# Mixing all 512 own tokens in one pass, one state at a time, in a two-role state-space, attention and feed-forward kernel

**Profiler page.** One profiled execution on the slowest core, in us unless ns is written; L12 is line 12 of the kernel. 1 busy time (PEld: TensorE's weight loads), 2 busy tenths in 40 slices (PEclk: granted clock), 3 DMA queues, 4 the chain that ended last, 5 costly groups with the idle time before them and its releaser, 6 DMA issues. The chain is left out here.

```text
span 202.1 us, 2284 instructions; the slowest of 8 cores (189.2 to 202.1 us)
## 1 busy us (share of the span) xinstructions
PE 155.0 (77%) x646; PEld 104.6 (52%) x646; DVE 133.7 (66%) x283; ACT 132.3 (65%) x248; POOL 91.9 (45%) x54
## 2 busy tenths in 40 slices
PE   4899996952285344776889549879896989899993
PEld 4434642640163222652354235344586979698992
DVE  0040036679999999967999959999854814556430
ACT  2151677699999988873257405374558779797951
POOL 1009992059997894985866443544412000000000
PEclk9979995576559655559999975799999999999999
DMA  4997000000000000000000000000000000000001
GB/s 57 304 308 258 3 0 0 5 0 0 0 2 0 0 6 0 2 3 0 0 0 0 0 0 0 2 3 2 0 0 0 3 0 0 0 3 0 0 3 58
DMA packets 1976, 5.17 MB, mean 26 GB/s; under 512 B 227, under 2 KB 867, under 8 KB 1956
## 3 DMA queue, kind: packets, MB, share of 16 engines
q1 hardware_dynamic: 1956, 4.92, 8.2%
HBM read 4.66 MB, written 0.26 MB: 24 GB/s over the span
## 5 line engine op out<-in xcount | busy, mean ns | idle before, releaser
L555 POOL TENSOR_TENSOR U<-U,cs 128x1024 f32<-128x1024 f32 x16 | 37.7, 2360 | 25.6 <-DVE U L970 16.6
L547 POOL TENSOR_TENSOR EP<-EP,one_role 128x1024 f32<-128x1024 f32 x14 | 32.7, 2371 | 14.6 <-ACT EP L706 14.6
L1258 PE MATMUL PS<-U,M 128*128 128x512 f32 x64 | 32.7, 641 | 0.2 <-issue 0.2
L1258 PE MATMUL PS<-front_rounded,pick 96*128 96x256 f32 x64 | 21.4, 431 | 10.6 <-ACT cs L730 8.4
L625 ACT ACT_TABLE_LOAD x19 | 24.4, 1283 | 7.8 <-issue 4.9
L720 ACT ACTIVATE A<-front,a_neg 128x256 f32<-128x256 f32 x64 | 26.9, 498 | 3.2 <-DVE U L970 3.2
L730 ACT ACTIVATE cs<-PS 128x512 f32<-128x512 f32 x16 | 9.5, 592 | 24.5 <-PE PS L1258 22.4
L1258 PEld LDWEIGHTS PS<-front_rounded,pick 96*128 96x128 f32 x64 | 14.0, 249 | 21.6 <-issue 20.7
L1258 PE MATMUL PS<-fa,WH 128*128 128x256 f32 x160 | 22.9, 291 | 1.6 <-DVE fa_t L1044 1.1
L1258 PE MATMUL PS<-front,M 128*128 128x256 f32 (+2 forms) x32 | 14.7, 577 | 10.5 <-ACT front L670 5.0
L970 DVE TENSOR_TENSOR_SCAN U<-A,state,PS 128x256 f32<-128x256 f32 x32 | 21.3, 726 | 2.1 <-issue 1.9
(11 more groups left out here) (115 smaller groups left out, 219.7 us busy)
## 6 DMA issues: line engine op xcount, KB each, us to landing
U<-fmats SPq DMA_DIRECT2D x4, 640.0 KB, 10.5
M<-mats SPq DMA_DIRECT2D x1, 704.0 KB, 12.6
M<-mats SPq DMA_DIRECT2D x1, 360.0 KB, 6.8
x_extra<-extra SPq DMA_DIRECT2D x1, 256.0 KB, 4.6
x_own<-own SPq DMA_DIRECT2D x1, 256.0 KB, 4.6
outT<-EP SPq DMA_DIRECT2D x2, 128.0 KB, 1.8
w_in<-w_x SPq DMA_DIRECT2D x1, 128.0 KB, 4.4
t_rep<-rep SPq DMA_DIRECT2D x1, 128.0 KB, 12.0
```

The costliest lines, as they stand in the source:

```text
L547: ended(pool.tensor_tensor(EP[:, n % NE, :, :], EP[:, n % NE, :, :], FP.dx[:, :, :], ALU.mult), "P")
L555: ended(pool.tensor_tensor(u, u, c, ALU.mult), h)
L1258: return te.matmul(out, w, x, start=start, stop=stop, **kw)
```

**Old kernel.**

| what | value |
|---|---|
| time before, median of 3 | 204.84 us (203.2 to 207.3) |
| span of the profiled execution (slowest core, core 3) | 202.1 us |
| odd cores 1, 3, 5, 7 | 199.4, 202.1, 201.0, 200.3 us |
| even cores 0, 2, 4, 6 | 189.2, 189.2, 194.2, 193.5 us |
| core 3 busy: PE, VectorE (DVE), ScalarE (ACT), GpSimd (POOL) | 155.0, 133.7, 132.3, 91.9 us |
| core 3, 60 to 80 us: PE, DVE, ACT, POOL busy | 9.19, 19.88, 17.91, 15.57 us |
| core 3, 160 to 200 us: PE, DVE, ACT, POOL busy | 36.68, 17.75, 31.36, 0.00 us |

**Task.**

```python
# 1. selective state-space mixing: inner width 256 (2 tiles of 128), 16 states, causal convolution of 4 taps
xb, z = split(xn @ W_in); xc = silu(causal_conv4(xb) + conv_b)
dr, B, C = split(xc @ W_xproj)                     # 8, 16, 16
dl = softplus(dr @ W_dt + b_dt)
h[t] = exp(dl * A) * h[t-1] + dl * B[t] * xc[t]    # per channel and state
y = (sum over states of h * C) + D_param * xc
x = x + (y * silu(z)) @ W_out
# 2. feed-forward, ternary weights with scales, hidden width 512
h = silu(x @ w1 * s1) * (x @ w2 * s2)
h = gelu(h @ h1 * sh1); h = gelu(h @ h2 * sh2); x = x + h @ w3 * s3
# 3. attention over heads; it reaches only the first 16 tokens of every sequence
# 4. the feed-forward of 2 again, same weights
```

**Change tried.** Halves A and B are mixed in one pass X over all 512 tokens, state by state: scans of 512 elements, one u of 1,024 for both channel tiles, no keep. The last state is scanned and multiplied in halves (scanh, gh, both on VectorE) so that the halves can be finished apart. Front M is 512 tokens wide and front N is gone. The input products alternate between two PSUM pairs. The sums of A and B have a bank each. All 16 V are on GpSimd (two were on VectorE). Two of the loads (the identity and the columns) go on ScalarE's queue, all others stay on SyncE's. The odd program, which was split in a near and a far part, is one piece. All orders are new: in the odd program X.u0 and X.u1 stand ahead of P.acc0, and every step of the feed-forward stands behind the last step of the mixing.

```diff
-NP = NS // 2
+LAST = NS - 1
-WARM = 8
+WARM = 2
 SECOND dve, from the first u:
-A.u0 P.acc0 C.some P.acc1 A.scan0 P.acc2 A.u1 P.acc3 P.acc4 A.scan1 P.acc5 P.acc6 P.V7 A.keep1 A.keep0 A.u2 N.bdr P.acc7 ...
+X.u0 X.u1 P.acc0 X.scan0 P.acc1 X.scan1 P.acc3 P.acc2 X.u2 P.acc4 X.scan2 P.acc5 X.u3 P.acc6 X.scan3 X.u4 X.scan4 P.acc7 X.u5
+...
+X.u11 P.acc15 X.scan11 X.u12 X.scan12 X.u13 X.scan13 X.u14 X.scan14 X.u15 A.scanh B.scanh B.gh A.gh B.y0 B.y1 A.y0 A.y1 A.yz
+B.yz A.res B.res A.fn0 A.fh0 A.fx0 B.fn0 B.fh0 B.fx0 ...
 SECOND pool:
+P.pad P.zero M.hist C.wh0 C.wl0 C.wh1 C.wh2 C.wh3 C.wl2 C.wl1 C.wl3 P.V0 P.V1 P.V3 P.V2 P.V4 X.g0 P.V5 P.V6 X.g1 X.g2 P.V7 P.V8
+X.g3 X.g4 P.V9 P.V10 X.g5 P.V11 X.g6 X.g7 P.V12 P.V14 P.V13 X.g8 P.V15 X.g9 X.g10 X.g11 X.g12 X.g13 X.g14 A.ob B.ob
...
-        FM = Front(N2, x_own[:, :], (6, 7), True, own_mr, own_mc, for_own, for_own_r)
-        FN = Front(N2, None, (6, 7), True, own_mr, own_mc, for_own, for_own_r)
+        FM = Front(H, x_own[:, :], (6, 7), True, own_mr, own_mc, for_own, for_own_r)
...
-            sp.dma_start(M[:, 0:P], mats[:, 0:P]).then_inc(ident_in, 16)
-            sp.dma_start(C[:, :], cols).then_inc(cols_in, 16)
+            act.dma_start(M[:, 0:P], mats[:, 0:P]).then_inc(ident_in, 16)
+            act.dma_start(C[:, :], cols).then_inc(cols_in, 16)
...
-                    for d, to in enumerate((FIRST_INPUT, b)):
-                        ended(dve.tensor_tensor(to, dx[:, d, :].unsqueeze(1).broadcast_to([P, 2, N2]), b, ALU.mult), h)
+                    ended(dve.tensor_tensor(inputs(n), FM.dx[:, :, :], bank(b_bank(n)).unsqueeze(1).broadcast_to([P, DT, H]), ALU.mult), "X")
...
-                    for d, inputs in enumerate((FIRST_INPUT, b)):
-                        for s in range(2):
-                            before = carried[:, p, d, s:s + 1] if h == "B" else 0.0 if R.first else state[:, p, d, s:s + 1]
-                            ended(dve.tensor_tensor_scan(U[:, g % NU, d, s, :], A[:, g % NA, d, s, :], inputs[:, s, :], before,
-                                                         ALU.mult, ALU.add), h)
+                    for d in range(DT):
+                        ended(dve.tensor_tensor_scan(U[:, n % NU, d, :], A[:, n % NA, d, :], inputs(n)[:, d, :], before(n, d),
+                                                     ALU.mult, ALU.add), "X")
...
-                def keep(h, p):
+                def gh(h, _):
+                    n, X = LAST, MIX[h]
+                    dve.wait_ge(*V.after("A.scanh"))
+                    dve.wait_ge(*V.after("B.scanh"))
+                    u = U[:, n % NU, :, X.part]
+                    ended(dve.tensor_tensor(u, u, cs[:, n % 2, X.part].unsqueeze(1).broadcast_to([P, DT, N2]), ALU.mult), h)
```

More of the change, by code:

```diff
@@ L59 @@
     "pe": """
[L60 to L63, removed]
@@ new lines @@
+S.vp3 X.B11 X.sum9 S.h0 X.C11 X.B12 S.h3 S.h2 X.sum10 X.C12 X.B13 X.sum11 S.hh0 X.C13 X.B14 X.sum12 S.hh3 S.hh2 X.C14 X.B15
+X.sum13 S.dn0 X.C15 T.co T.vo X.sum14 T.ci T.vi B.sum A.sum T.q T.k T.v T.kk T.vv T.ck B.out T.vk A.out T.vit T.qq0 B.fm0 T.cq0
+A.fm0 T.rep A.fv0 B.fv0 T.vq0 T.logit0 B.vp0 B.vp1 B.gp0 B.gp1 T.pt0 A.gp0 B.vp2 B.vp3 B.gp2 A.gp1 T.att0 B.gp3 A.vp0 A.vp1
+T.qq1 T.cq1 T.vq1 A.vp3 A.gp3 A.vp2 A.gp2 T.logit1 B.h0 A.h0 T.pt1 A.h3 B.h3 T.att1 B.h2 T.qq2 A.h2 T.cq2 B.hh0 T.vq2 A.hh0
@@ L85 @@
[L85 to L88, removed]
@@ L108 @@
[L108 to L111, removed]
+C.taps P.cent M.cent P.var M.var P.px0 P.px1 M.px1 P.xp M.pz1 M.px0 P.dt1 P.dt0 M.pz0 M.xp P.B0 P.B1 M.dt0 X.C0 X.B1 X.B0 M.dt1
@@ new lines @@
+C.count P.B2 X.C1 X.B2 P.B3 X.C2 X.B3 P.B5 P.B4 P.B6 X.C3 X.B4 P.B7 X.sum0 P.B8 X.sum1 X.C4 X.B5 X.sum2 X.C5 X.B6 P.B9 P.B10
+X.C6 X.B7 X.sum3 X.C7 X.B8 P.B11 X.sum4 P.B12 X.C8 X.B9 X.sum5 P.B13 X.sum6 X.C9 X.B10 X.sum7 X.B11 X.C10 P.B14 P.B15 X.sum8
+X.C11 X.B12 X.sum9 X.B13 X.C12 X.sum10 X.B14 X.C13 X.sum11 X.sum12 X.C14 X.B15 X.sum13 X.C15 X.sum14 B.sum A.sum A.out B.out
+A.fm0 B.fm0 A.fv0 B.fv0 A.gp0 A.vp0 A.gp1 A.vp1 B.gp1 B.vp1 B.vp0 A.gp3 A.vp3 B.gp0 B.vp3 B.gp3 A.gp2 A.vp2 B.gp2 B.vp2 A.h0
@@ L122 @@
+A.gg4 A.gg7 B.gg4 B.gg5 B.gg7 A.gg6 B.gg6
 """,
     "dve": """
[L124 to L127, removed]
@@ L398, in hybrid_kernel @@
         x_in = {"M": own_in, "P": extra_in, "S": extra_in}
-        SEVERAL = {"pe": {}, "act": {"E": DT, "dec": 2 * DT}, "dve": {"acc": DT, "u": DT, "scan": 2 * DT}, "pool": {"hist": DC - 1}}
+        SEVERAL = {"pe": {}, "act": {"E": DT, "dec": DT}, "dve": {"acc": DT, "scan": DT, "scanh": DT}, "pool": {"hist": DC - 1}}
         class Role:
@@ L414, in hybrid_kernel, with by_role @@
         ROLES = Role(True), Role(False)
-        for name in ("A.fres1", "B.fres1"):
-            assert ROLES[0].V.after(name) == ROLES[1].V.after(name)
-        def by_role(e, k, common, first, near, second):
+        def by_role(e, k, common, first, second):
             e.wait_ge(role_in, 16)
@@ L422, in by_role @@
             common()
-            e.br_eq(is_first, 0, on_true=f"near_{k}", on_false=f"__if_{k}_true")
-            with nc.body(f"near_{k}", valid_engines=[e.engine]):
-                e.sem_inc(arrived, 1)
-                near()
-                e.br(f"__if_{k}_false")
-            for half, program in (("true", first), ("false", second)):
-                with nc.body(f"__if_{k}_{half}", valid_engines=[e.engine]):
-                    if program is first:
-                        e.sem_inc(arrived, 1)
+            e.br_eq(is_first, 0, on_true=f"second_{k}", on_false=f"first_{k}")
+            for name, program in (("second", second), ("first", first)):
+                with nc.body(f"{name}_{k}", valid_engines=[e.engine]):
+                    e.sem_inc(arrived, 1)
                     program()
@@ L547, in V_, with g @@
                     ended(pool.tensor_tensor(EP[:, n % NE, :, :], EP[:, n % NE, :, :], FP.dx[:, :, :], ALU.mult), "P")
[L549 to L555 removed]
+                def g(_, n):
+                    pool.wait_ge(*S.after(f"X.cc{n}"))
+                    pool.wait_ge(*V.after(f"X.scan{n}"))
+                    u = U[:, n % NU, :, :]
+                    ended(pool.tensor_tensor(u, u, cs[:, n % 2, :].unsqueeze(1).broadcast_to([P, DT, H]), ALU.mult), "X")
                 def ob(h, k):
@@ L933, in acc @@
                         e = EP[:, n % NE, d, :]
-                        ended(dve.scalar_tensor_tensor(e, e, 1.0, bank(PREFIX_BANKS[n % 3]), ALU.mult, ALU.mult,
-                                                       accum_out=state[:, n // 2, d, n % 2:n % 2 + 1]), "P")
-                def u(h, p):
-                    dve.wait_ge(*E.after(f"{h}.B{p}"))
-                    dve.wait_ge(*made(f"{FRONT_OF[h]}.dx"))
-                    if p:
-                        dve.wait_ge(*V.after(f"{h}.scan{p - 1}"))
-                    elif h == "B":
-                        dve.wait_ge(*V.after(f"A.scan{NP - 1}"))
-                    dx = FRONT[FRONT_OF[h]].dx
-                    b = bank(b_bank(MIX[h].before + p)).rearrange("p (s t) -> p s t", s=2)
-                    for d, to in enumerate((FIRST_INPUT, b)):
-                        ended(dve.tensor_tensor(to, dx[:, d, :].unsqueeze(1).broadcast_to([P, 2, N2]), b, ALU.mult), h)
@@ L950, in scan @@
-                def scan(h, p):
-                    dve.wait_ge(*S.after(f"{h}.dec{p}"))
-                    dve.wait_ge(*V.after(f"{h}.u{p}"))
-                    if p >= NU:
-                        dve.wait_ge(*E.after(f"{h}.sum{p - NU}"))
-                    elif h == "B":
-                        dve.wait_ge(*E.after(f"A.sum{NP + p - NU}"))
-                    elif p == 0:
+                        ended(dve.scalar_tensor_tensor(e, e, 1.0, bank(PREFIX_BANKS[n % 2]), ALU.mult, ALU.mult,
+                                                       accum_out=state[:, n, d:d + 1]), "P")
@@ new lines, in u @@
+                def u(_, n):
+                    dve.wait_ge(*E.after(f"X.B{n}"))
+                    dve.wait_ge(*made("M.dx"))
+                    if n >= 2:
+                        dve.wait_ge(*V.after(f"X.scan{n - 2}"))
+                    if n:
+                        dve.wait_ge(*S.after(f"X.cc{n - 1}"))
+                    elif R.first:
+                        for d in range(DT):
+                            dve.wait_ge(*V.after(f"S.su{d}"))
+                            dve.wait_ge(*V.after(f"S.sg{d}"))
+                    ended(dve.tensor_tensor(inputs(n), FM.dx[:, :, :], bank(b_bank(n)).unsqueeze(1).broadcast_to([P, DT, H]), ALU.mult), "X")
@@ L958, in scan, with before @@
+                def before(n, d):
+                    return 0.0 if R.first else state[:, n, d:d + 1]
+                def scan(_, n):
+                    dve.wait_ge(*S.after(f"X.dec{n}"))
+                    dve.wait_ge(*V.after(f"X.u{n}"))
+                    if n >= NU:
+                        dve.wait_ge(*E.after(f"X.sum{n - NU}"))
+                    elif n == 0:
                         for part in range(WPARTS):
```

(132 more changed lines are left out.)

230 lines of the change are left out of this document (105 added, 125 removed).

**After the run.** Run time went up by 7.6%.

The kernel after takes 222.81 us (median of 5 runs, 218.72 to 229.04) against 204.84 us: ratio 1.076, interval 1.068 to 1.085. It is slower, outside the predicted range.

A forecast was written before the change was run, and what follows sets the result against it. The prediction took the odd cores, waiting for VectorE in the mixing, as the bound: mixing ending near 128 us, feed-forward from 138 to 140, then 57 of TensorE, given as a span of about 198, scaled to 201 us, range 194 to 207.

The forecast's parts named there:

- The odd cores set the end: Whole kernel: the odd cores finish last, and from first u to last scan, 99 us, VectorE is what they wait for.
- forecast 198: Whole profiled span: about 198 us, against 202.1 before; scaled to the time, 201 us.
- forecast 81: Odd cores' mixing: 81 us, with VectorE at about 78 and GpSimd at 73 waiting for each other a little.
- forecast 78: VectorE's work in the odd cores' mixing: about 78 us, from u 19.5, scans 38, acc 19.5 and gh 1.3.
- put at 47 us: Start of the odd cores' mixing: first u at about 47 us instead of 43, behind the 512-token front.
- forecast 128: End of the odd cores' mixing: near 128 us instead of 142.
- the forecast had 57: TensorE's stretch from the feed-forward's start to the end on odd cores: 57 us, against 61 before.
- 138 to 140: Start of half A's feed-forward on odd cores: about 138 to 140 us, some 10 us after the mixing, against 137.93 before.
- The way to 210 us: Rival in the mixing: VectorE and GpSimd stall at each state, 92 us, total 210; slower by over 2% had chance 0.16.

**Why the prediction was wrong.**

The forecast was 201 us (194 to 207); the kernel takes 222.81 us, and the measured ratio to the kernel before is 1.076 (1.068 to 1.085). The eight cores run two programs, and the main cause lies in the one that was not looked at. The even cores went from 189 to 194 us to 214 to 217 us and became the slowest, because of two new orders in their program: the whole front of 512 tokens stands ahead of the first step of the mixing, and the first half of the tokens (A) no longer goes on to its feed-forward while the second is mixed. The kernel before, with its scans of 256 elements and nothing of the change but these two orders on the even cores, takes 218.56 us against 205.57 (ratio 1.051, 1.042 to 1.059), and VectorE's last step on core 6 moves from 190.8 to 210.7 us; in the changed kernel it is at 212.7.

- **"The odd cores set the end": the step that failed.** It was true of the kernel before (199 to 202 us against 189 to 194) and was carried over to the one after without a look at the even program. Everything that was forecast after it was forecast for the odd cores.
- **The odd cores came out near the forecast, in part by luck.** They span 195 to 199 us (forecast 198). The mixing, from the first product u to the end of the last scan, fell from 99 to 77.4 us (forecast 81), with VectorE busy for 76.4 us of it (forecast 78): it hardly waited, although GpSimd had 74 us of work beside it. But the first u, put at 47 us for 43 before, came at 47.6 us on core 7 and at 49.9 to 50.0 on the other three, 7 to 10 us later than before. On these three the two errors cancel, so that the last scan ends at 127.3 to 127.4 us (forecast 128). From the first feed-forward step to the end it was 59 to 61 us, where the forecast had 57 (and its 138 to 140 with 57 make 195 to 197, not 198).
- **The way to 210 us that the prediction named** (VectorE and GpSimd stall at each state, 92 us of mixing) did not happen. The time ended on that side by a way that was not in the text.
- **The mixing of the even cores got no shorter**: 72.6 before, 72.8 us after on core 6. VectorE's busy time in it fell by 3.7 us (67.8 to 64.1), while on the odd cores it fell by 14.1 (90.5 to 76.4). By the groups of core 6's trace, which overlap a little, the scans took 3.1 us less, the products u 1.3 less, and some 6 us of copied columns and of steps of the second front and of half A left the stretch; but three groups of small steps, of the same count, took 4 us more, and VectorE's waits, above all for TensorE's broadcasts and ScalarE, grew from 4.8 to 8.7 us. Why these grew was not tried.
- **The whole front first: 6 to 8 us at the start.** The first u came at 51.4 instead of 41.2 us on core 6, and 4.4 of these 10.1 us are the pause before the even program: with the two programs swapped it came at 47.0. With the pause, the order of the early steps and the warm-up all put back to those of before, it came at 49.1: the convolution is 8.8 us of TensorE instead of 5.2, and all behind it is as wide. The kernel before hid the second half of its front inside the mixing; with both orders put into it, its first u came 7.8 us later.
- **Half A held: 10 us behind the mixing.** Before, A's feed-forward ran on TensorE 4.1 us after the last scan, and its output and norm matmuls during the mixing; after, 17.9 us. The kernel before with A held back alone takes 210.69 us (ratio 1.038, 1.025 to 1.052), its even cores 203 to 207 us, and 87.0 instead of 77.0 us lie behind the last scan of core 6; in the changed kernel 88.5 do. The forecast had this cost for the odd cores, where the mixing, 22 us shorter, paid it. In both kernels A's held steps share TensorE with the attention; with A held alone the attention took the delay, in the changed kernel mostly what follows it (8.3 of 11.6 us). That second split was not tried by itself.
- **The clock is a part of that cost.** Behind the mixing TensorE of core 6 was granted 1.00 of full speed before and 0.88 in the changed kernel (0.96 with A held alone, 0.89 with both orders), and the same 320 feed-forward matmuls took 50.2 instead of 44.5 us. With filler matmuls there the kernel takes 218.12 us; on the core where they raised the clock most, from 0.88 to 0.96, the stretch is 85.8 us long instead of 88.8, where it was 77.0 in the kernel before. So in the changed kernel at least 3 of some 12 us are the clock, and its share beyond that is open. With A held alone in the kernel before it is the smaller part: 0.04 of 87.0 us is 3.5 us, so at least 6.5 of the 10.0 us are not the clock, an estimate. Both runs that put only the new order into the kernel before had the clock fall too, so it came with the order.
- **The pause of 4.2 us** before the even program was real, and was not the cause: with the two programs swapped the kernel takes 219.74 us and the even cores 214.5 to 216.6.

Still open are some 3 us of the even cores' extra time beyond the two orders (span of core 6: 213.5 us with them alone, 216.9 in the changed kernel), and whether the front made first costs the even cores as much when A is not held.

**What to carry to other kernels.**

Where cores run different programs, write down the span of each role and sum up the change for each: here a role 8 to 13 us below the slowest core had that much slack, and lost 22 to 27. Merging two passes into one buys fewer and longer instructions and pays with overlap, namely the second half's preparation that was hidden in the first half's pass, and the first half's continuation that was hidden in the second's; it gains only on a core whose pass gets shorter by more than that (by 22 us on the odd cores, where VectorE lost 14.1 us of work and most of its waits; not at all on the even ones, where it lost 3.7 us of work and waited 3.9 longer). A cheap test is to give the old kernel the new order alone.

**What was not expected of the hardware.**

- A role's program that is laid behind the other one starts 4.2 to 4.8 us late: TensorE's first step after the branch was at 8.26 us with 4.23 us of "issue" in front, and at 3.96 us when the same program was laid first; then the other role's cores had 4.80 us. The Trainium skill, "Runtime: NRT & Kernel Launch", section "Instruction fetch mechanics", says that "A taken branch whose target isn't in the current 2-page window forces a DMA fetch of the target page before execution can continue". The traces agree in that the pause follows the layout; the fetch itself is not seen in them.
- An earlier start was not kept. With that pause gone the first u of core 6 came 4.4 us earlier and its last scan only 0.6 us earlier. In that run the granted clock of core 6 was 0.62 from 90 to 100 us and 0.70 from 100 to 110, where it had been 1.00 and 0.66, and over the whole span the even cores had 0.835 to 0.843 instead of 0.858 to 0.864. This may be a part of it; it was not tried.
- More clock gave little time back. Fillers raised the granted clock of core 6 from 0.61 to 0.71 of full speed between 140 and 150 us and from 0.71 to 0.95 between 150 and 160, and the stretch from the last scan to the end stayed within 0.4 us; over that stretch the clock rose by only 0.02, since it fell again later. On core 2 it rose from 0.88 to 0.96, and the stretch fell from 88.8 to 85.8 us.
